# Cross-attention steps of a decoder block: the scores issued between the attention-values product and the transposes

### Which function is being tuned?

```python
x = x + attn(layernorm(x), Wqkv, Wout)
x = x + xattn(layernorm(x), ctx, ctx, w_q, w_k, w_v, w_o)
x = x + ffn(layernorm(x), W_fc, ln_w, ln_b, W_proj)

# xattn
qh, kh, vh = (heads(u @ w.T) for u, w in ((q, w_q), (k, w_k), (v, w_v)))   # 16 heads of 64
scores = jnp.where(causal, qh @ kh.T / 8, -inf)
out = softmax(scores) @ vh
return merge(out) @ w_o.T
```

### What was edited?

In the seven cross steps i = 0 to 6 the call of `b_s` is moved into `b_group`, between `av` and the wait for the transposes. The last step, i = 7, is left as it was. The arguments of each call, the other engines' lists and all buffers stay.

```diff
-            def b_group(i, w, mo=None, freed=None, count=None, ln=None, n=None, ln_freed=None):
+            def b_group(i, w, mo=None, freed=None, count=None, ln=None, n=None, ln_freed=None, scores=None):
                 pi, pw = (i, w - 1) if w else (i - 1, 3)
                 first = isinstance(i, int) and i == 0 and w == 0
                 if not first:
                     av_waits(X, pi, pw)
                     av(X, pi, pw, vB)
+                if scores is not None:
+                    b_s(*scores)
                 tr_waits(X, i, w)
                 if ln is not None:
                     pe.wait_ge(*ln_freed)
                     pe.wait_ge(ln.xn_ready, n + 1)
                     tr_with_ln(X, i, w, ln, n)
                 else:
                     tr(X, i, w)
                 if mo is not None:
                     c_tr_waits(mo, w // 2, freed, count)
                     c_tr_64(mo, w // 2)
...
                 if late_ln:
-                    b_group(i, 0)
+                    b_group(i, 0, scores=(i, 2))
                 else:
-                    b_group(i, 0, ln=X, n=n, ln_freed=(X.resid_done, NB * i - 1))
-                b_s(i, 2)
+                    b_group(i, 0, ln=X, n=n, ln_freed=(X.resid_done, NB * i - 1), scores=(i, 2))
...
-                    b_group(i, 1)
+                    b_group(i, 1, scores=(i, 3))
                 else:
-                    b_group(i, 1, mo, X.v_ready, 4 * i + 4)
-                b_s(i, 3)
+                    b_group(i, 1, mo, X.v_ready, 4 * i + 4, scores=(i, 3))
...
-                    b_group(i, 2, ln=C, n=m, ln_freed=(X.resid_done, NB * i))
+                    b_group(i, 2, ln=C, n=m, ln_freed=(X.resid_done, NB * i), scores=(n, 0))
                 else:
-                    b_group(i, 2)
-                b_s(n, 0)
+                    b_group(i, 2, scores=(n, 0))
...
-                    b_group(i, 3)
+                    b_group(i, 3, scores=(n, 1))
                 else:
-                    b_group(i, 3, mo, X.kd_ready, 3 * n + 3)
-                b_s(n, 1)
+                    b_group(i, 3, mo, X.kd_ready, 3 * n + 3, scores=(n, 1))
```

### What did one profiled run look like?

How to read it: one execution, slowest core, us unless ns; L and a number is a source line. 1 busy time by engine, 2 the same in 40 slices (tenths; PEclk the granted TensorE clock), 3 DMA queues, 4 the chain that set the end, 5 groups by cost and what they waited for, 6 DMA issues and landing times.

```text
span 501.2 us, 16034 instructions
## 1 busy us (share of the span) xinstructions
PE 489.6 (98%) x5874; PEld 442.6 (88%) x5874; DVE 348.6 (70%) x1503; ACT 360.2 (72%) x1147; POOL 249.6 (50%) x248
## 2 busy tenths in 40 slices
PE   7988999999999999999999999999999999999997
PEld 7877998998899898898899899899989989988796
DVE  5988877887754454688785576576658667566786
ACT  4388676867776688976876887787687779677832
POOL 2797678667853333322652463345165236333650
PEclk9999999999999999999999999999999999999999
DMA  8501110111010410000000000000002000000001
GB/s 272 201 3 42 46 43 4 42 44 40 5 67 1 151 40 3 22 2 2 6 20 1 2 23 3 1 22 1 3 1 85 3 23 2 1 23 3 1 1 65
DMA packets 11348, 16.55 MB, mean 33 GB/s; under 512 B 784, under 2 KB 9360, under 8 KB 11280
## 3 DMA queue, kind: packets, MB, share of 16 engines
q1 hardware_dynamic: 11280, 15.60, 9.3%
HBM read 13.50 MB, written 2.10 MB: 31 GB/s over the span
## 4 chain that ended last, share of the span: by engine, by line
PE 81%; DVE 7%; ACT 5%; issue 3%; POOL 1%; DMA 1%; SPq 0%; ACTq 0%; DVEq 0%; POOLq 0%
PE ps_p L415 14%; PE ps_p L417 12%; PE ps_p L416 12%; PE ps_o L441 8%; PE ps_s L599 5%; PE ps_t L478 4%; PE ps_x L415 3%; PE ps_x L416 3%; PE ps_x L417 3%; ACT prob L989 3%; PE ps_p L537 2%; PE ps_p L619 2%; PE ps_p L618 2%; PE ps_x L654 2%; PE ps_x L655 2%
## 5 line engine op out<-in xcount | busy, mean ns | idle before, releaser
L989 ACT ACTIVATE prob<-prob,mx 128x128 f32<-128x128 f32 x384 | 148.9, 393 | 24.1 <-DVE mx L1347 23.9
L1762 POOL TENSOR_TENSOR prob<-prob,rc 128x512 f32<-128x512 f32 x96 | 103.0, 1081 | 112.8 <-DVE rc L1354 110.9
L989 ACT ACTIVATION_READ_ACCUMULATOR prob<-prob,mx 128x1 f32 x384 | 73.6, 192 | 0.0
L971 ACT ACTIVATE probT<-ps_t 128x512 f32<-128x512 f32 x96 | 52.0, 596 | 20.6 <-PE ps_t L478 18.1
L1347 DVE CUSTOM_DVE_ANT_0 prob<-ps_s,mask_c 128x128 f32<-128x128 f32 x256 | 56.8, 286 | 8.1 <-issue 5.1
L1358 DVE TENSOR_TENSOR ol<-ps_o,oh 128x512 fp32r<-128x512 f32 x48 | 32.7, 681 | 30.9 <-ACT oh L971 30.9
L1769 POOL TENSOR_TENSOR ropec<-ropec,ropes 128x256 f32<-128x256 f32 x64 | 46.4, 751 | 4.6 <-DVE ropes L1375 3.3
L1846 POOL TENSOR_TENSOR grstd<-gvareps,neghalf 128x1 f32<-128x1 f32 x16 | 8.8, 549 | 60.0 <-DVE gvareps L1545 60.0
L1850 POOL TENSOR_TENSOR g<-g,lnw_bc 128x1024 f32<-128x1024 f32 x14 | 33.6, 2403 | 8.1 <-DVE g L1550 8.1
L415 PE MATMUL ps_p<-ch,w 128*128 128x256 f32 x128 | 36.5, 285 | 0.7 <-ACT q_t L1113 0.2
L971 ACT ACTIVATE oh<-ps_o 128x512 fp32r<-128x512 f32 x48 | 28.4, 591 | 11.5 <-PE ps_o L441 10.2
(11 more groups left out here) (260 smaller groups left out, 1656.2 us busy)
## 6 DMA issues: line engine op xcount, KB each, us to landing
stage<-wx SPq DMA_DIRECT2D x8, 512.0 KB, 3.5
craw<-ctxT SPq DMA_DIRECT2D x8, 256.0 KB, 2.9
out<-x_sb SPq DMA_DIRECT2D x7, 256.0 KB, 2.2
x_sb<-x SPq DMA_DIRECT2D x1, 1536.0 KB, 9.8
w1raw<-wqkv SPq DMA_DIRECT2D x2, 512.0 KB, 6.9
fraw<-wfcT SPq DMA_DIRECT2D x1, 1024.0 KB, 5.3
fraw<-wprojT SPq DMA_DIRECT2D x1, 1024.0 KB, 7.8
x_sb<-x SPq DMA_DIRECT2D x2, 256.0 KB, 4.1
```

Source lines behind the costliest of these rows:

```text
L971: return nc.scalar.activation(out, in_, ACT.Copy)
L989: last = nc.scalar.activation(p, p, ACT.Exp, bias=mx[:, t % 4, h:h + 1], scale=-1.0, accum_out=sm[:, t % 4, h:h + 1])
L1762: tt(p, p, bcast(rc[:, t % 4, :], P), ALU.mult).then_inc(ph.normed, 1)
```

### How long did it take before?

| | |
|---|---|
| time, median of 3 runs | 502.7 us (502.54 to 502.98) |
| profiled execution, its own time | 502.99 us |
| its span | 501.2 us |
| TensorE matmul busy | 489.6 us (98%) |
| ScalarE busy | 360.2 us (72%) |
| VectorE busy | 348.6 us (70%) |
| GpSimd busy | 249.6 us (50%) |
| TensorE on the chain that ended last | 81% |
| TensorE clock granted, in tenths | 9 (full) in all 40 slices |

### What was expected?

The prediction took TensorE to bound the cross steps, its matmuls busy for 98% of the span. Five steps losing 0.55 us each, 2.75 us in all, with nothing gained, gave 505.4 us, range 501.5 to 507.5 us.

### What happened to the run time?

The edit cost 1.0% of the run time.

The changed kernel takes 508.2 us (median of 4 runs, 507.77 to 508.52) against 502.8 us for the kernel before in the same job: a ratio of 1.0103, with a 95% interval of 1.009 to 1.0116. It is slower by 5.5 us, about twice the loss that was forecast, and outside the range.

The account below looks back on a forecast made before the run.

Parts of the forecast that it names:

- the slack ahead of the key projection: Window 1, steps 2 to 6: first query projection's copy ends at 338.51, first key projection starts at 338.82, 0.31 us later.
- the wait for the key copies: Cross steps: the earlier scores want the key copies sooner, which may add some tenths of a us.
- a permuted cluster costs TensorE the same: Cross-step clusters: no matmul is removed, TensorE's sum stays 3.00 us, and any cost of the new tile-shape order is zero.
- the saving of 0.15 us in each cluster: Rival: scores and transposes share 64-row tiling, saving drain in 28 clusters, 4.2 us, ending at 501.2 us; chance of faster 0.16.
- window 1 loses 0.55 us in each of five steps: Steps 2 to 6: ScalarE's list runs 0.83 us later, so the key projection starts late; 2.75 us in all.
- nothing on the path gets shorter: Cross steps: a window's masking still waits for its transposes, which end where the scores ended; no gain.

### Why the forecast had the right cause and about half of its size

The main cause: in window 1 of steps 2 to 6 the scores, 0.83 us of matmuls, now stand ahead of the feed-forward transposes. ScalarE's fixed list waits for these, so the copy of the first query projection ends 0.83 us later, counted from the start of the cluster, and TensorE's first key projection, which writes the bank that this copy empties, waits for it by 0.57 us in the first and 0.65 to 0.66 us in the other four of the five steps. In all this costs 3.76 us by the traces. With only those five clusters put back to the old order the time fell from 508.2 to 504.1 us; with TensorE's order left as the change has it and ScalarE doing an exponential ahead of the late copy it fell to 505.1 us, while that same list in the kernel before moved nothing (502.75 against 502.76 us). The second cause, 1.25 us by the traces, is the wait of the earlier scores of window 2 for VectorE's key copy.

So the forecast of 2.75 us failed in two terms of its sum: it took the slack ahead of the key projection too large, 0.31 us where 0.17 us could be used, and it put the wait for the key copies at "some tenths" that its total left out.

Point by point:

- **That a permuted cluster costs TensorE the same: right.** The cluster of values, scores, transposes and feed-forward transposes takes 3.00 us in either order. With the scores of window 2 put back and ScalarE's exponential moved ahead of the late copy, 21 of 28 clusters are still in the new order, and the kernel took 503.07 us against 502.86 us, a ratio of 1.0006 (0.9995 to 1.0017). The Trainium skill, on the page TensorEngine Tiling (Array Packing), section Key Properties, says that a change of the tiling mode drains TensorE. The traces agree in so far as each change of shape shows a short interval between the last start before it and the first start behind it: 0.20 us behind the values product and 0.15 us at each of the two changes that follow, while the feed-forward transposes follow the other transposes, of the same shape, by 0.06 us. But the three intervals are the same in the kernel before and in the changed one, and so is their sum; the saving of 0.15 us in each cluster, which the forecast named as the way to a faster kernel, is not there.
- **That window 1 loses 0.55 us in each of five steps, 2.75 us in all: right in cause, too small.** The gap was estimated from 0.83 us of delay less 0.31 us of slack. Slack was counted from the recorded end of the query copy, as if the key projection could start at that moment. In the trace of the changed kernel the copy ends at 341.87 us and the waiting matmul starts at 342.01 us, so 0.14 us have to be added: the gap is 0.66 us. The key projection then starts slowly (0.43 us for its first three matmuls where 0.35 us is the pace). With the scores of window 2 put back, which leaves little but this cause, steps 2 to 6 lose 3.76 us, 0.75 us each; with ScalarE's exponential moved ahead as well, 0.22 us of that loss stay.
- **That the earlier scores want the key copies sooner, which may add some tenths: the term that was left out of the total, and the other part of the miss.** The scores of the next group in window 2 need VectorE's key copy. Before, the transposes stood in that time. In the kernel before, in the step whose rows the forecast rested on, the copy ended 0.13 us ahead of the point where the values product lets the next group start (342.63 and 342.76 us; VectorE, then TensorE):

```profile
341.94 0.69 DVE L1468 COPY k_t<-ps_p 128x512 f32<-128x512 f32 x1 [0.57 <-PE ps_p L417]
...
342.76 0.27 PE L455 MATMUL ps_x<-const,fn 64*128 64x64 f32 x1
```

But scores start 0.25 to 0.26 us after the copy's recorded end (in the changed kernel 346.16 after 345.90 us), so 0.12 us are lost. In step 0 the copy stands behind a reciprocal that waits 1.36 us for ScalarE, and TensorE idles 0.74 us; the forecast took one steady step for all. By the trace this wait costs 0.79 us in the first two steps and 0.46 us in steps 2 to 6, 1.25 us in all; with these clusters put back alone the time fell by 1.8 us, to 506.4 us.

- **That nothing on the path gets shorter: right.** The masking of the scores that a cluster issues waits for that cluster's transposes, which now end where the scores ended. One wait of 1.03 us for GpSimd's probabilities, in window 1 of step 1, was indeed filled by the scores there (0.22 us are left); but 0.69 us of waiting came up right behind it, where the output projection waits for VectorE, and that cluster gained nothing. The waits before (first line) and in the changed kernel:

```profile
206.95 0.71 PE L478 MATMUL ps_t<-const,prob 64*128 64x64 f32 x16 [1.03 <-POOL prob L1762]
...
207.56 0.71 PE L478 MATMUL ps_t<-const,prob 64*128 64x64 f32 x16 [0.22 <-POOL prob L1760]
209.28 0.39 PE L415 MATMUL ps_x<-w,oh 128*128 128x256 f32 x1 [0.69 <-DVE xl L1335]
```

From the end of self-attention to window 1 of the last step the changed kernel loses 5.01 us by the traces: 3.76 us (window 1, steps 2 to 6), 0.46 us (window 2, the same steps) and 0.79 us (window 2, first two steps). These parts come from the kernel with window 2 put back and add up by construction. The kernel with window 1 put back tests the first of them: there steps 2 to 6 came back by 3.67 us.

ScalarE works its list strictly in order: in the changed kernel it idled 1.40 us for the feed-forward transposes although the exponential behind them could already run, as it did when it was listed first. The Trainium skill says the same, on the page Perfetto Trace Analysis, section Per-engine timelines: ScalarE, VectorE and GpSimd are strict FIFO, while TensorE can pull weight loads ahead.

Left open: the exact split, since an earlier TensorE makes VectorE's list the late one (values to scores in window 2 grew from 5.57 to 6.43 us over five steps once the query copy no longer held TensorE).

### What carries over to other kernels?

Changing the order of work on a saturated engine cost nothing by itself here (3.00 us in either order); what counted was the earliest consumer of whatever now ends later. Follow such a delay through that consumer's in-order list to the next buffer that the saturated engine wants back, and compare the delay with the slack there, not with the idle share of the other engine (ScalarE was 72% busy and still held TensorE). Count slack to the first matmul that can start, not to the end of the copy, read that lag where the trace of the kernel before already shows the wait, and do it for the first steps of the loop as well as for a steady one: short margins, 0.31 us and 0.13 us here, decide.

### What was not expected of the hardware?

From the recorded end of a copy to the first matmul that waits for it, TensorE takes 0.14 us at the key projections behind ScalarE (341.87 to 342.01 us) and 0.25 to 0.26 us at the scores behind VectorE (183.81 to 184.06, 345.90 to 346.16, and 343.78 to 344.04 us in the kernel with the changed ScalarE list). A wait that has no margin of that size is a gap, although the profile draws the copy as done. Both lags stand in step 0 of the kernel before, where the same two waits bind: 0.14 us (179.07 to 179.21 us) and 0.25 us (183.72 to 183.97 us).

The size goes with the place in TensorE's list, not with the engine that made the copy. In the changed kernel it is 0.06 us behind VectorE at an output projection (209.22 to 209.28 us), 0.14 us behind VectorE at a late feed-forward product (499.62 to 499.76 us), and 0.26 us behind GpSimd at a values product of self-attention (42.97 to 43.23 us). Over the seven traces, 106 of 114 such waits (those with more than 0.06 us of idle time) sort by the number of separate semaphore waits that TensorE's list records between the end of the copy and the matmul: 0.05 to 0.06 us with none, 0.14 to 0.15 us with one, 0.26 us with two. No run changed that number alone, so it is not shown as the cause.
